# Attention and routed experts on eight cores: query spreading, token cleaning, hidden copies, routing weights and the split of one late job, reordered

## What was changed

Ahead of the windows, four dummy matmuls behind the first query projection go, and the clean of the normalised tokens takes one instruction in place of two. In window 1 the spreading of queries over heads moves ahead of the copy of a key half. The clean of delta moves from behind a clip to ahead of it. In the last window the exponential of the logits moves behind the copies of job 3, and the table load and SiLU of the first jobs move up there. The own tokens' weights are computed in window 5, one tile's routing later. Job 5's up projection is split in two by contraction half, the halves around the last output projection. Behind it the order of hidden products, turns and copies is another, the routing weights are written out by VectorE on tokens (8 products of 56x256) and turned by 8 transposes of TensorE in place of 32 small matmuls, and the factors, turns and down projections are interleaved by jobs.

```diff
@@ -55,10 +55,11 @@
 HUGE = 1.0e30
 K_BANK, S_BANK, O_BANK, M_BANK = (4, 5), 0, 6, 7
 JOB_BANKS = ((7, 7), (7, 7), (7, 4), (4, 5), (4, 5), (0, 1), (2, 3), (0, 1))
-TURN_BANKS = (6, 4, 5, 4, 5, 6, 2, 0)
-TURN_ORDER = (0, 1, 2, 5, 3, 4, 6, 7)
-HIDDEN_ORDER = {0: 1, 1: 1, 2: 1, 5: 2, 6: 3, 3: 4, 4: 4, 7: 5}
-WT_BANKS = (6, 7, 1, 3)
+TURN_BANKS = (6, 4, 5, 4, 2, 6, 3, 0)
+TURN_ORDER = (0, 1, 2, 5, 3, 6, 4, 7)
+HIDDEN_ORDER = {0: 1, 1: 1, 2: 2, 5: 3, 3: 4, 6: 5, 7: 6, 4: 7}
+WEIGHED_ORDER = (1, 2, 3, 3, 4, 4, 5, 5)
+WT_BANKS = (6, 4, 6, 1)
 DOWN_BANK = 5
 EARLY_IN = 2 * KH + 2 + 1 + KH + B * CH
 PACK = 3 * H + E + 1 + KH * E + 2 * KH * F + H + NT * S + KH * H
@@ -162,7 +163,9 @@
         ctx_tail = sb("ctx_tail", [128, TAILS, KH, CW])
         room_h = sb("room_h", [128, max(HEADS * KH * HEAD, PIECE)])
         ctx_head = room_h[:, 0:HEADS * KH * HEAD].rearrange("p (b k t) -> p b k t", b=HEADS, k=KH)
-        k_sb = sb("k_sb", [128, 2, KH, CW])
+        room_k = sb("room_k", [128, max(2 * KH * CW, JOBS * 128)])
+        k_sb = room_k[:, 0:2 * KH * CW].rearrange("p (b j t) -> p b j t", b=2, j=KH)
+        w_rep = room_k[:, 0:JOBS * 128].rearrange("p (g e f) -> p g e f", g=JOBS, e=GE)
         room_v = sb("room_v", [128, max(2 * CH * NH * VW, JOBS * SUB * 128)])
         v_sb = room_v[:, 0:2 * CH * NH * VW].rearrange("p (b c h x) -> p b c h x", b=2, c=CH, h=NH)
         v_pairs = room_v[:, 0:2 * CH * NH * VW].rearrange("p (b c a x) -> p b c a x", b=2, c=CH * NH // 2, a=4)
...
@@ -488,17 +490,17 @@
                             tokens_turned(tile)
                         if w == 0:
                             values_saved(0, 1)
+                        if not general and w == 1:
+                            act.wait_ge(q_clean, 3)
+                            queries_spread(slice(2, 3))
                         if w + 1 < windows:
                             keys_saved(w + 1, 1)
                         if not general and w == 0:
                             turned(2, slice(TT, TOK), 0)
-                        if tile is not None and odd:
+                        if tile is not None and odd and w < windows - 1:
                             exp_logits(tile)
                         if not general and w == 0:
                             sum_head(1, 0)
-                        if not general and w == 1:
-                            act.wait_ge(q_clean, 3)
-                            queries_spread(slice(2, 3))
                         if not general and 0 < w < windows - 1:
                             sum_head(w + 1, 1)
                     if c == 2:
@@ -526,6 +528,11 @@
                         else:
                             early_saved(2 + c, 0)
                             early_saved(2 + c, 1)
+                        if c == 1:
+                            if tile is not None:
+                                exp_logits(tile)
+                            nc.scalar.activation(warm[:], ident[0:1, 0:1], ACT.Silu)
+                            silu_early(slice(0, FIRST))
 
                 if not general:
                     turned(1, slice(0, TT), None)
@@ -544,21 +551,18 @@
                             exponential(n + 1)
                         side(w, c)
 
-                silu_early(slice(0, FIRST))
                 nc.scalar.activation(sh_gu[:, 0], sh_gu[:, 0], ACT.Silu).then_inc(s.silu_ready, 1)
                 silu_early(slice(FIRST, EARLY))
                 silu_late(5)
                 silu_late(6)
                 nc.scalar.activation(warm[:], ident[0:1, 0:1], ACT.Exp)
-                for j in range(FIRST - 1):
+                tokens_turned(NT - 1)
+                for j in range(FIRST):
                     hidden_turned(j)
-                tokens_turned(NT - 1)
-                hidden_turned(2)
-                hidden_turned(5)
                 exp_logits(NT - 1)
                 nc.scalar.activation(warm[:], ident[0:1, 0:1], ACT.Silu)
                 silu_late(7)
-                for j in (3, 4, 6, 7):
+                for j in TURN_ORDER[FIRST:]:
                     hidden_turned(j)
                 act.wait_ge(s.y_psum, 1)
                 nc.scalar.copy(y_half, PS[OWN:OWN + S, DOWN_BANK, 0:H]).then_inc(s.y_half, 1)
@@ -613,8 +617,7 @@
 
                 def clean_normalised(i0, i1):
                     dst, src = xh[:, i0:i1], xn[:, i0:i1]
-                    step(nc.vector.tensor_scalar(dst, src, 0.0, None, ALU.min))
-                    nc.vector.scalar_tensor_tensor(out=dst, in0=src, scalar=0.0, in1=dst, op0=ALU.max, op1=ALU.add
+                    nc.vector.scalar_tensor_tensor(out=dst, in0=src, scalar=0.0, in1=src, op0=ALU.min, op1=ALU.max
                                                    ).then_inc(xh_ready, 1)
 
                 def queries_saved(js, cols, src, number):
@@ -709,8 +712,6 @@
                             scalar=-HUGE, in1=biased[:].rearrange("p (k e) -> p k e", k=NG), op0=ALU.add, op1=ALU.add))
                         first_best(cand, e_left, E, TOPK)
                         nc.vector.tensor_scalar(pick[:, t], e_left[:, 0:E], TAKEN, None, ALU.is_equal).then_inc(s.pick_ready, 1)
-                        if t == 0:
-                            token_weights()
 
                 def token_weights():
                     dve.wait_ge(s.pick_ready, 1)
@@ -734,7 +735,6 @@
                 if not general:
                     nc.vector.memset(gsc[:, NG:], TOP_SENTINEL)
                     nc.vector.memset(cand[:, E:], TOP_SENTINEL)
-                    nc.vector.memset(w_halves[:], 0.0)
                     step(nc.vector.memset(ones[:], 1.0))
                     dve.wait_ge(x_own_in, 16)
                     moments([x_sb[:, 0]], 0)
@@ -783,10 +783,11 @@
                             route(tile - 1, 1)
                             route(tile - 1, 2)
                         if c == 1:
-                            token_delta(tile)
                             token_moments(tile)
                         if c == 2:
                             token_first(tile)
+                    if first and (u, c) == (5, 1):
+                        token_weights()
                     if tile is not None and odd:
                         if c == 2:
                             route(tile, 0)
@@ -810,6 +811,7 @@
                             token_second(tile)
                         if tile is not None and not odd and c == 1:
                             token_raw(tile)
+                            token_delta(tile)
                         if n + 1 < CH * windows:
                             clip(n + 1)
                         if not general and n == 0:
@@ -820,32 +822,54 @@
                 last = NT - 1
                 attention_output(B - 1)
                 dve.wait_ge(s.silu_ready, 1)
-                hidden_early(slice(0, FIRST))
+                hidden_early(slice(0, 2))
+                dve.wait_ge(s.silu_ready, 2)
+                hidden_shared()
                 token_raw(last)
                 token_delta(last)
                 token_moments(last)
+                hidden_early(slice(2, 3))
                 token_first(last)
                 hidden_late(5)
+                dve.wait_ge(s.silu_ready, 3)
+                hidden_early(slice(3, 4))
+                for stage in range(3):
+                    route(last, stage)
                 hidden_late(6)
-                dve.wait_ge(s.silu_ready, 3)
-                hidden_early(slice(FIRST, EARLY))
-                hidden_shared()
-                route(last, 0)
-                route(last, 1)
+                dve.wait_ge(s.pos_psum, 1)
+
+                def repeat_weights(i):
+                    for half in range(2):
+                        experts = slice(half * E // 2 + 2 * GE * i, half * E // 2 + 2 * GE * (i + 1))
+
+                        def repeated(a):
+                            return a.unsqueeze(2).to_broadcast([S, 2 * GE, FS])
+
+                        nc.vector.scalar_tensor_tensor(
+                            out=w_rep[half * OWN:half * OWN + S, 2 * i:2 * i + 2].rearrange("p g e f -> p (g e) f"),
+                            in0=repeated(PS[0:S, M_BANK, experts]), scalar=CAP - 0.5, in1=repeated(wtok[:, experts]),
+                            op0=ALU.is_lt, op1=ALU.mult).then_inc(s.weights_ready, 1)
+
+                repeat_weights(0)
                 hidden_late(7)
-                route(last, 2)
-                dve.wait_ge(s.pos_psum, 1)
-                for half in range(2):
-                    experts = slice(half * E // 2, (half + 1) * E // 2)
-                    nc.vector.scalar_tensor_tensor(out=w_halves[half * OWN:half * OWN + S], in0=PS[0:S, M_BANK, experts], scalar=CAP - 0.5,
-                                                   in1=wtok[:, experts], op0=ALU.is_lt, op1=ALU.mult).then_inc(s.weights_ready, 1)
-                for i in range(JOBS // 2):
+
+                def weigh_hidden(jobs):
+                    i, at = jobs.start // 2, jobs.start % 2 * 128
```

(81 more changed lines are left out.)

## The computation

```
x = x + xattn(layernorm(x), ctx, mask)     # x 8x56x256, ctx 8x1500x256, 16 heads of 16
x = x + ffn(layernorm(x))
# xattn: q = hs@Wq.T+bq; k, v = at@Wk.T+bk, at@Wv.T+bv   (each cleaned of NaN, limited to +-1e4)
#   probs = softmax(clip(q.k/4, -50, 50)), masked keys at -50
#   delta = clean(ctx@Wo.T+bo)*rs; layer norm of delta with gamma, beta
# ffn: scores = sigmoid(x@gate_w); best 4 of 8 groups, then best 6 of 64 experts, at most 48 tokens each
#   y = sum over chosen experts of w_e * (silu(x@w_gate[e]) * (x@w_up[e])) @ w_down[e]   (width 96)
#   + (silu(x@ws_gate) * (x@ws_up)) @ ws_down
```

## The kernel as it stood

| what | before |
|---|---|
| time, median of 3 runs | 147.93 us (147.68 to 148.08) |
| the profiled execution: its own time, its span | 147.7 us, 145.1 us |
| spans of the eight cores | 144.6 to 145.1 us |
| granted TensorE clock, mean by core | 0.994 to 1.000 |
| busy: TensorE, VectorE, ScalarE | 133.7, 87.7, 79.2 us |
| chain that ended last: TensorE, VectorE, ScalarE | 76%, 11%, 6% |
| last down projection ends | 140.7 us |

### Profiler output for the unedited kernel

The page is one execution under the profiler, slowest core; times in us unless marked ns, Lnnn a source line. Parts: engine busy times, 40 slices in busy tenths (PEclk is TensorE's granted clock), DMA queues, the critical chain, the costliest instruction groups (busy, mean ns, idle before and its releaser), DMA issues.

```text
span 145.1 us, 4218 instructions; the slowest of 8 cores (144.6 to 145.1 us)
## 1 busy us (share of the span) xinstructions
PE 133.7 (92%) x1748; PEld 88.4 (61%) x1748; DVE 87.7 (60%) x294; ACT 79.2 (55%) x133; POOL 10.7 (7%) x24
## 2 busy tenths in 40 slices
PE   5999998998999989999999999999989897989980
PEld 5985666765767756756666556575544345566640
DVE  1564882899364981689872068677248879855010
ACT  4005959359776679667567648665534848610010
POOL 7204000000000210000310000011000011000000
PEclk9999999999999999999999999999999999999998
DMA  4799999999999999999999100059999999700000
GB/s 107 202 298 318 299 349 304 334 317 328 329 322 309 347 312 327 322 307 314 294 318 304 61 5 2 5 125 325 268 269 324 350 319 315 311 15 7 0 5 27
DMA packets 7455, 34.07 MB, mean 235 GB/s; under 512 B 878, under 2 KB 3350, under 8 KB 5766
## 3 DMA queue, kind: packets, MB, share of 16 engines
q1 hardware_dynamic: 7142, 33.45, 73.2%
q10 hardware_dynamic: 288, 0.28, 0.8%
HBM read 33.67 MB, written 0.06 MB: 233 GB/s over the span
## 4 chain that ended last, share of the span: by engine, by line
PE 76%; DVE 11%; ACT 6%; issue 3%; POOL 1%; POOLq 0%; ACTq 0%; DVEq 0%
PE PS L975 14%; PE PS L894 12%; PE PS L883 10%; PE PS L911 9%; PE PS L1184 7%; PE PS L929 6%; PE PS L987 4%; PE PS L938 2%; PE PS L1014 2%; PE PS L1034 2%; ACT p_sb L417 2%; PE PS L982 1%; PE PS L960 1%; PE PS L1173 1%; DVE rden L657 1%
## 5 line engine op out<-in xcount | busy, mean ns | idle before, releaser
L417 ACT ACTIVATE p_sb<-PS,sc_bias,sc_scale 125x896 f32<-125x896 f32 (+1 forms) x24 | 26.3, 1096 | 17.9 <-PE PS L911 17.9
L642 DVE TENSOR_SCALAR p_sb<-p_sb 125x896 f32<-125x896 f32 (+1 forms) x24 | 15.0, 624 | 24.5 <-ACT p_sb L417 24.4
L894 PE MATMUL PS<-wv_raw,ctx_tail 128*125 128x256 f32 (+1 forms) x96 | 25.2, 396 | 0.0
L975 PE MATMUL PS<-w_slots,ownT 128*64 128x384 f32 x112 | 20.5, 496 | 0.8 <-ACT room_q L455 0.5
L883 PE MATMUL PS<-ctx_tail,wk_raw 128*128 128x376 f32 x56 | 20.6, 491 | 0.0
L894 PEld LDWEIGHTS PS<-wv_raw,ctx_tail 128*125 128x125 f32 (+1 forms) x96 | 16.7, 187 | 4.0 <-ACT k_sb L398 0.6
L911 PE MATMUL PS<-q_bd,k_sb 32*125 32x112 f32 (+1 forms) x384 | 16.9, 290 | 1.3 <-ACT k_sb L398 1.1
L929 PEld LDWEIGHTS PS<-p_sb,room_v 125*32 125x32 f32 (+1 forms) x768 | 10.9, 109 | 9.9 <-issue 8.1
L392 ACT ACTIVATE room_h<-room_h 128x1124 f32<-128x1124 f32 x14 | 15.9, 1137 | 0.0
L314 POOL TENSOR_TENSOR rstd<-var_eps,neg_half 112x1 f32<-112x1 f32 (+1 forms) x10 | 7.2, 722 | 109.7 <-DVE var_eps L606 109.7
L911 PEld LDWEIGHTS PS<-q_bd,k_sb 32*125 32x125 f32 (+1 forms) x384 | 12.7, 183 | 3.9 <-ACT k_sb L398 1.4
(11 more groups left out here) (148 smaller groups left out, 150.8 us busy)
## 6 DMA issues: line engine op xcount, KB each, us to landing
w_slots<-in_wgu SPq DMA_DIRECT2D x7, 1536.0 KB, 12.4
room_h<-in_ctx SPq DMA_DIRECT2D x8, 1124.0 KB, 10.6
w_slots<-in_wd SPq DMA_DIRECT2D x4, 1536.0 KB, 17.3
ctx_tail<-in_ctx SPq DMA_DIRECT2D x7, 376.0 KB, 8.5
room_h<-in_wgu SPq DMA_DIRECT2D x1, 1536.0 KB, 7.9
pack<-in_pack SPq DMA_DIRECT2D x1, 1168.5 KB, 17.1
ctx_tail<-in_ctx SPq DMA_DIRECT2D x2, 188.0 KB, 6.2
x_sb<-in_x SPq DMA_DIRECT2D x1, 336.0 KB, 7.3
```

What stands on the lines that cost most here:

```text
L417: nc.scalar.activation(p_sb[0:r, n % 2].rearrange("p (g x) -> p g x", g=NG4), PS[0:r, S_BANK:S_BANK + GR, 0:KH * PAIR], ACT.Exp, bias=sc_b ...
L642: nc.vector.tensor_scalar(p, p, EXP_MIN, EXP_MAX, ALU.max, ALU.min).then_inc(s.p_ready, 1)
L894: ins = mm(PS[0:rows[c], K_BANK[half], c % 2 * H:(c % 2 + 1) * H], ctx_tail[:, w % TAILS, k, keys], wv_raw[:, k], start=(k == 0), stop=(k ...
L975: ins = mm(PS[half * OWN:(half + 1) * OWN, JOB_BANKS[j][u], 0:JW], ownT[:, k], weights[:, half, u, k], start=(k == 0), stop=(k == KH - 1))
```

## Measured

Change in run time: +12.5%.

| what | before | after |
|---|---|---|
| time, median | 147.9 us (147.68 to 148.08, 4 runs) | 166.44 us (165.77 to 166.87, 4 runs) |
| ratio after to before | | 1.1254, 95% interval 1.1217 to 1.1291 |
| profiled execution: its own time, span | 147.7, 145.1 us | 166.66, 165.2 us |
| TensorE busy, matmuls recorded | 133.7 us, x1748 | 155.1 us, x1684 |
| granted TensorE clock, mean by core | 0.994 to 1.000 | 0.817 to 0.824 |

The account below looks back on a forecast made before the run. TensorE, busy for 92% of the span, was taken to set the time nearly everywhere. Gains of 0.8 + 0.3 + 0.3 + 0.3 + 0.7 = 2.4 us, less 0.4 us for moved waits, gave 145.9 us, range 145.1 to 147.3 us.

Parts of the forecast that it names:

- The 0.8 us: At the start: removing the four dummy matmuls (1.07 us) ahead of the first key projection gains 0.8 us.
- The terms in the windows: In the windows: shorter TensorE waits for key copies, hidden copies and attention output return 0.3 us each.
- The term behind the windows: Behind the windows: small matmuls go, down projections start earlier but are interleaved with turns; the end gains 0.7 us.
- The earlier first down projection: Behind the windows: the first down projection starts about 2.2 us earlier than at 130.20.
- the twelve turns between the down projections: In the down projections: six weight and six hidden turns make 1.5 us beside the 10.54 us.
- The slower way that was named: Chance of slower 0.07: VectorE feeds down projections late (129.5 us, 1 us stalls), key inputs land late; about 148.6 us.

## Afterwards

### Why the prediction was wrong

The forecast was 145.9 us (145.1 to 147.3), from 2.4 us of gains less 0.4 us; measured were 166.44 us. Every term was priced at the full clock that the trace of before shows, and the failing step is the first one: that the four dummy matmuls ahead of the first key projection are 0.8 us of pure cost on TensorE's chain, with the clock the same without them.

**The main cause.** With those dummies gone, the real key products start at 7.4 to 8.5 us instead of 8.8 to 9.5 us, and at about 12 us the granted clock falls from 1.00 to 0.81 for the remaining 150 us, on all eight cores in the profiled execution, on only some pairs of cores (0 and 1, 2 and 3 and so on) in others, which is enough to set the time. TensorE is busy 155.1 us instead of 133.7 us, and being the bound, it sets the end: VectorE's last addition ends at 158.1 to 160.5 us instead of 141.2 to 141.7 us. The proof is from both sides: the changed kernel with only the dummies put back took 148.27 us, and the kernel before with only the dummies taken out took 165.71 us, both on one chip. The rest of the change is no part of it.

**The 0.8 us was real.** In the kernel before without dummies, the two cores that kept the full clock had spans of 144.2 and 143.8 us, from 145.0 and 144.6 us. The fall of the clock costs the cores that took it some twenty times as much: their spans are 162.6 to 163.4 us.

**What the dummies did.** They held the real products back by about 0.9 us. An idle wait in their place did almost as well (full clock in 9 of 10 executions), two dummies likewise (9 of 10), and four dummies behind the key products not at all (0 of 6). With the schedule of the changed kernel but the identity matrix as the weights of the first key projection, the clock stayed full in 9 of 10. So an idle TensorE is not what brings the fall, and the load that these products put on early probably is: the run with the identity was on a chip on which the changed kernel itself did not run, so this last is argued, not shown. The Trainium skill, "TensorE: Matmul & The Clock Gate", Part 1, section "Seeing it yourself", tells of a peak-current limiter that takes a whole die to 13/16 of the clock once three of its cores run dense matmuls, and that depends on the data. The level (13/16 is 0.8125, in the rows 0.81, which is 1.95 GHz and neither of the levels of 1.2 and 2.4 GHz) agrees, and so does the effect of the light weights, as far as it is shown. That the whole die falls does not: here cores 0 and 1, or 4 and 5, fell by pairs while others of their die kept 1.00 until their last stretch. And the kernel before ran on all eight cores at full clock in 55 of 55 executions, though the page would have one budget 1.95 GHz for such a load. A rival by this page was not in the forecast, and should have been.

**The terms in the windows were right, some too small.** At full clock (dummies put back, undisturbed cores), the last output projection starts at 111.5 to 112.0 us, from 113.5 to 114.0 us. The three terms forecast there, of 0.3 us each, made 0.9 us; about 2.0 us came, on core 0 0.2 us of it from the start. On cores 0, 2 and 3 TensorE's wait for key copies went from 1.1 to 0.7 us, and its waits for hidden copies (0.5 us) and for the attention output (0.4 us) are gone.

**The term behind the windows had the wrong sign.** A gain of 0.7 us was forecast. On core 0 of that kernel the time from the last output projection to the end of the down projections is 139.23 - 111.82 = 27.4 us, from 140.64 - 113.87 = 26.8 us: a loss of 0.6 us. The earlier first down projection was forecast well in kind (14.6 us behind the projection, from 16.2 us: 1.6 us against 2.2 us), but the interleaved stretch takes 12.8 us and not 12.0 us: the twelve turns between the down projections make 1.8 us and not 1.5 us, and the down projections, now in four pieces, 11.1 us and not 10.5 us:

```profile
126.39 1.51 PE PS L1208 x12
127.90 0.37 PE PS L1197 x2
128.27 1.45 PE PS L1208 x12
129.72 0.80 PE PS L1007 x6
130.52 0.22 PE PS L1197 x2
130.74 2.74 PE PS L1208 x24
133.48 0.37 PE PS L1197 x2
133.85 5.36 PE PS L1208 x48
```

**A second clock loss, not forecast.** Ahead of the first down projection TensorE now waits for VectorE (0.4 and 0.7 us, among short turns; busy 2.5 of 4 us), and on some cores the clock then is at 0.50, the level of 1.2 GHz, for some 3.4 us. On such a core the down stretch took 14.4 us instead of 12.8 us, and the slowest core counts. With the first dummies alone the kernel took 148.27 us, 0.34% above before; with five more dummies in that wait no core fell to half clock, and it took 147.7 us, 0.9926 of the time of before on that chip. The kernel before took 147.78 and 148.49 us on the two chips, so some 0.6 us is what these runs give the late dummies.

**A loss behind the last addition, not forecast either.** Even the cores that were not at half clock ahead of their last addition gained almost nothing. With the first dummies put back, the last addition of these six cores ends at 139.8 to 140.3 us instead of 141.2 to 141.7 us, 1.3 us earlier, but their spans are 144.1 to 145.1 us against 144.6 to 145.1 us. The last addition of core 0, before and then with the change and the dummies:

```profile
141.11 0.42 DVE L852 TENSOR_TENSOR delta<-raw,t_a 56x256 f32<-56x256 f32 x1
139.70 0.42 DVE L876 TENSOR_TENSOR delta<-raw,t_a 56x256 f32<-56x256 f32 x1
```

The spans of this core are 145.0 and 144.6 us, so behind the addition 3.5 us pass before and 4.5 us after. On all cores it is 3.3 to 3.9 us in the two kernels without the change and 4.3 to 5.1 us in the nine kernels with it. In the latter ScalarE's closing instruction ends 0.5 to 1.8 us behind those of the other engines on every core; in the former it never does. No run here took out the part of the change that brings this, so its cause stays open. It is 1 us on every core, beside the half clock that costs 1.6 us on some; together they use up what the windows gained.

**The slower way that was named did not happen.** It was VectorE feeding the down projections late, with 1 us of stalls between jobs, and key inputs that land too late for a gain; no such stall stands in the chain behind the first of them, and the key products did start about 0.9 us earlier.

**What stays open.** Why 0.4 to 0.9 us of delay decides whether the clock falls, and whether it is the later start or the light stretch ahead of the key products that helps, as every run that kept the clock by a delay had both; whether other engines' work takes part (with VectorE's statistics moved behind the scores, 2 of 4 executions kept the full clock, on the chip on which the changed kernel itself did not run); and why a pair of cores falls where another, with the same start times, does not. Current itself was not measured.

### What to carry to other kernels

Matmuls on dummy data ahead of real work may do more than they seem to: before taking them out, check the granted clock of all cores in several executions, since a clock that falls once can stay down to the end. A term that starts dense work sooner on all eight cores needs a rival in which the clock changes, priced, by this case, at some 12% of the whole time. And where a reordering leaves gaps on TensorE ahead of a dense stretch, look for half clock behind them and try to fill them, as the slowest core sets the time. Last, a gain at the last computing instruction is not yet a gain of the span: compare the stretch behind it too, which here was 1 us longer after the change.

### What the runs showed of the hardware

- A third level of TensorE's granted clock, 0.81, reached at about 12 us and kept to the end in every profiled execution that had it, here with TensorE 94% busy. No wait in the changed kernel brought it back to 1.00; core 7 went from 0.81 to 0.50 and back to 0.81.
- It falls by pairs of cores (0 and 1, 2 and 3, 4 and 5, 6 and 7): in each of the 26 executions in which some cores fell, profiled or not, both of a pair fell or neither. Five of them hold a pair with a mean clock of 0.84 to 0.96, which was down for a part of the time only; none of those five was profiled.
- It seems to depend on the numbers multiplied: the identity matrix for the key weights in the first projection alone, with the same instructions, kept the full clock in 9 of 10 executions, where the changed kernel had it in 0 of 8, though not on the same chip.
- It is a matter of odds near the edge: in the kernels with a delay ahead of the key products or light weights 4 of 50 executions still fell; in the changed kernel as it is all 8 did.
- Half clock (0.50) came on some cores of an execution and not on others with the same instructions: with the first dummies put back, cores 4 and 5 of eight had it behind 4 us in which TensorE was busy 2.5 us.
